# Expert results stored by block and gathered per half batch, in a kernel of two transformer layers on one core

**Trace summary.** The page is one execution under the profiler, slowest core; times in us unless marked ns, Lnnn a source line. Parts: engine busy times, 40 slices in busy tenths (PEclk is TensorE's granted clock), DMA queues, the critical chain, the costliest instruction groups (busy, mean ns, idle before and its releaser), DMA issues.

```text
span 1742.8 us, 39533 instructions
## 1 busy us (share of the span) xinstructions
PE 1457.6 (84%) x15186; PEld 665.6 (38%) x15186; DVE 1256.4 (72%) x2017; ACT 1169.8 (67%) x2373; POOL 380.3 (22%) x429
## 2 busy tenths in 40 slices
PE   5678998999998888649999999899988977889970
PEld 3324443443444355402222222222222223688960
DVE  6787777777786256598999999699979952342354
ACT  7537687777777655408899998699877976534431
POOL 5310000000000256400000001100112330356774
PEclk9869899999999899958999999799999998999985
DMA  4512423224220345310011111011200230567863
GB/s 144 192 55 82 145 87 132 104 100 154 83 98 18 100 120 158 119 63 8 33 45 41 37 46 57 21 40 38 68 24 26 71 107 26 149 174 225 249 194 97
DMA packets 126188, 162.37 MB, mean 93 GB/s; under 512 B 14998, under 2 KB 97562, under 8 KB 125744
## 3 DMA queue, kind: packets, MB, share of 16 engines
q1 hardware_dynamic: 115888, 134.62, 24.7%
q0 software_dynamic: 10112, 25.23, 3.8%
HBM read 90.95 MB, written 74.63 MB: 95 GB/s over the span
## 4 chain that ended last, share of the span: by engine, by line
PE 19%; DVE 18%; DMA 11%; issue 9%; ACT 4%; POOL 3%; SPq 1%; ACTq 0%; POOLq 0%; DVEq 0%
DVE row_max L636 14%; DMA sorted_in<-v_all,slots 8%; PE bank L603 6%; PE banks L579 4%; PE banks L547 2%; PE banks L1462 2%; PE banks L1452 2%; ACT probs L690 2%; DMA qk_parts<-parts 1%; POOL pair_out L1254 1%; DVE probs L1795 1%; PE banks L1407 0%; PE banks L334 0%; PE banks L1420 0%; DMA pair_out<-k_work,pairs 0%
## 5 line engine op out<-in xcount | busy, mean ns | idle before, releaser
L636 DVE TENSOR_REDUCE row_max<-banks 128x2 f32<-128x1024 f32 (+3 forms) x896 | 939.3, 1104 | 140.5 <-PE banks L553 74.9
L690 ACT ACTIVATE probs<-banks 128x512 f32<-128x512 f32 (+3 forms) x1792 | 879.9, 551 | 212.2 <-PE banks L579 109.0
L603 PE MATMUL bank<-probs,v_ones 128*32 128x256 f32 (+3 forms) x7168 | 540.7, 379 | 19.8 <-ACT o_sums L701 16.8
L579 PE MATMUL banks<-q_work,k_work 51*128 51x512 bf16 (+3 forms) x1792 | 387.4, 375 | 60.5 <-DMA q_work<-max_T 43.2
L547 PE MATMUL banks<-k_work,q_work 48*128 48x512 bf16 (+3 forms) x1792 | 367.7, 383 | 78.9 <-DVE row_max L636 61.6
L579 PEld LDWEIGHTS banks<-q_work,k_work 51*128 51x128 bf16 x1792 | 102.6, 93 | 432.2 <-ACT probs L690 322.3
L729 POOL DMA_DIRECT2D heads_out<-o_sums x64 | 35.6, 557 | 1024.9 <-ACT o_sums L701 1024.9
L603 PEld LDWEIGHTS bank<-probs,v_ones 128*32 128x32 f32 x7168 | 148.1, 110 | 257.3 <-ACT probs L690 184.2
L547 PEld LDWEIGHTS banks<-k_work,q_work 48*128 48x128 bf16 x1792 | 95.4, 96 | 145.8 <-DVE row_max L636 111.0
L2023 ACT ACTIVATE rope<-banks,expert 128x256 f32<-128x256 f32 x184 | 71.6, 474 | 99.4 <-PE banks L1452 97.2
L1462 PE MATMUL banks<-expert,rope 128*128 128x128 f32 x736 | 93.5, 282 | 9.9 <-ACT rope L2023 9.9
(11 more groups left out here) (200 smaller groups left out, 1165.8 us busy)
## 6 DMA issues: line engine op xcount, KB each, us to landing
expert<-expert_rows SPq DMA_DIRECT2D x46, 578.0 KB, 4.2
sorted_in<-front SPq DMA_DIRECT2D x32, 516.0 KB, 5.6
qk_parts<-parts SPq DMA_DIRECT2D x64, 256.0 KB, 3.4
heads_out<-o_sums POOLq DMA_DIRECT2D x64, 256.0 KB, 4.7
q_work<-qk_parts SPq DMA_DIRECT2D x64, 128.0 KB
k_work<-qk_parts SPq DMA_DIRECT2D x64, 128.0 KB
parts<-sorted_in SPq DMA_DIRECT2D x46, 129.0 KB, 3.6
q_work<-qk_parts SPq DMA_DIRECT2D x64, 64.0 KB
```

The costliest lines, as they stand in the source:

```text
L579: last = pe.matmul(to[par][:, 0:G - c0], k[r:r + M1, pair, kt * P:(kt + 1) * P], q[r:r + M1, pair, qh * G + c0:(qh + 1) * G], start=True, ...
L603: last = pe.matmul(bank[7][32 * j:32 * j + 32, c0 + part * w:c0 + (part + 1) * w], v_ones[i % QB][:, kt, j, :], prob_slots[:, (e + j) % RI ...
L636: dve.tensor_reduce(row_max[:, qt, 2 * pair:2 * pair + 2, kh], self.buf_of("chunk", g, c)[:, :, 0:width], AX.X, ALU.max).then_inc(s["chunk ...
L690: act.activation(prob_slots[:, e % RING, 0:width], banks46[:, e % EXP_BANKS, 0:width], ACT.Exp, scale=SCALE).then_inc(s["exps"], 1)
```

**Timings so far.**

- time, median of 3: 1740.66 us (1740.58 to 1741.68)
- profiled execution, its own time: 1744.65 us
- its span: 1742.8 us
- busy share of the span: PE, DVE, ACT, POOL: 84%, 72%, 67%, 22%
- mean granted TensorE clock: 0.918 of full speed
- row scatters (`sorted_in<-v_all,slots`, POOL), x64: 62.7 us busy, 100.4 us idle just before them
- last group of attention, expert blocks, tail: about 1444 to 1488, 1488 to 1698, 1698 to 1743 us of the span

**Task.**

```python
x = x + attn_layer(layernorm(x), ...)            # 16 heads of 8, causal, then a GELU MLP
# second layer, on layernorm(x):
x1 = _layernorm(x + attn_out, g1, be1)           # full attention, 16 heads of 8
gate_logits = x1 @ Wg + bg                       # 8 experts
topk_p, topk_i = jax.lax.top_k(softmax(gate_logits), 2)
topk_p = topk_p / jnp.sum(topk_p, axis=-1, keepdims=True)
h = gelu(x1 @ W1[e] + b1[e])                     # 128 -> 512, for the chosen experts e
y = h @ W2[e] + b2[e]                            # 512 -> 128
out = x + _layernorm(x1 + sum_e topk_p[e] * y[e], g2, be2)
```

**Change tried.** Each block's result is stored by SyncE as it stands (`store_y`), to a tensor `ys_d` per section. When all 23 blocks of a section are stored, Pool gathers, for each half batch, the rows of its four tiles and two choices, eight indirect DMAs of 128 rows, straight into the tile that the weighted sum reads; sums, roots and finishes are put at other blocks. Section 0 places its rows by block from the start, section 1 keeps its regions and gets gather addresses from `place`. The 129th column, the pair numbers, and the Pool work of the last finishes go. The third batch's ranks and row numbers are made in the last attention group and behind it, ahead of the first block, and TensorE waits for them there. The first rows are loaded after the last group's row maxima in SyncE's order, five blocks ahead instead of four.

```diff
-SLOTS = REGION * SIDES * P
-RD = D + 1
-FILL_RUN, FILL_ROWS = 8, SLOTS // P
-UNUSED = 1.0e6
+SLOTS = BLOCKS * SIDES * P
+FILL_RUN = 8
...
-X_BUFS = 5
-PLACES = BLOCKS * SIDES
+X_BUFS = 6
 KEPT = 12
 LANES = 4
 ON_WAY = (1, 2, 2)
-GIVEN_FIRST = 4
+GATHERED = (2, LANES)
...
+RANKS_LATE = 26
+BANKED = {(SORT_GROUP, RANKS_UNIT): ("ranks", 0), (NG - 1, RANKS_LATE): ("ranks", 1)}
...
-        pair_d = nc.dram_tensor("pair_out", [TOPK * T, D], F32, kind="Internal").ap()
+        xs_d = [nc.dram_tensor(f"sorted_in{i}", [n, D], F32, kind="Internal").ap() for i, n in enumerate((SLOTS, REGION * SIDES * P))]
+        ys_d = [nc.dram_tensor(f"sorted_out{i}", [SLOTS, D], F32, kind="Internal").ap() for i in range(SECTIONS)]
...
-                        pe.wait_ge(end["slots"], 1)
+                        pe.wait_ge(end["slots"], g + 1)
...
-        LOAD_AT, COMBINE_AT, MOMENTS_LATE = (11, 12, 14, 16), (13, 15, 17, 19), (14, 16, 18, 20)
-        NORMAL_AT, FINISH_AT, OUT_AT = (15, 17, 19, 21), (16, 18, 20, 22), (17, 19, 21, 22)
-        ROOT_AT = (8, 11, 14, 17)
-        RANKS_FIRST, ROWS_FROM = 1, BLOCKS - 3
+        LOAD_AT, COMBINE_AT, MOMENTS_LATE = (4, 8, 12, 16), (7, 11, 15, 19), (8, 12, 16, 20)
+        NORMAL_AT, FINISH_AT, OUT_AT = (12, 17, 21, 22), (13, 18, 22, 22), (14, 19, BLOCKS, BLOCKS)
+        ROWS_FROM, ROWS_LATE = BLOCKS - 3, (2, 2, 1)
...
             def load_rows(m):
                 section, j = divmod(m, BLOCKS)
-                sp.wait_ge(end["blocks"], section + 1)
                 if j == 0:
                     wait_lanes(sp, scatter_number(section * (STAGES - 1), TOPK * (TILES if section else ST) - 1))
                 if m >= X_BUFS:
                     sp.wait_ge(end["xsT"], m - X_BUFS + 1)
-                which = sp.value_load(block_row[0:1, section, j:j + 1], min_val=0, max_val=REGION - 1)
                 rows = xs_d[section].rearrange("(n k p) d -> n p k d", k=SIDES, p=P)
-                sp.dma_start(xs_in[:, m % X_BUFS, :, :], rows[bass.ds(which, 1), :, :, :].rearrange("o p k d -> (o p) k d")
-                             ).then_inc(xs_here[m % X_BUFS], 16)
-
-            def load_pairs(q, k):
-                n = HALVES * q + k
-                section = q // JOINED
-                wait_lanes(sp, given_number(BLOCKS * (section + 1) - 1, SIDES - 1))
-                if n >= SETS:
-                    sp.wait_ge(end["sum"], GT * (n - SETS + 1))
-                at = q * TILES + k * GT
-                rows = pair_d.rearrange("(i t p) d -> i p t d", i=TOPK, p=P)
-                for i in range(TOPK):
-                    sp.dma_start(y_picked[:, n % SETS, i, :, :], rows[i, :, at:at + GT, :]).then_inc(picked_up[n % SETS], 16)
+                if section:
+                    sp.wait_ge(end["blocks"], section + 1)
+                    which = sp.value_load(block_row[0:1, j:j + 1], min_val=0, max_val=REGION - 1)
+                    src = rows[bass.ds(which, 1), :, :, :].rearrange("o p k d -> (o p) k d")
+                else:
+                    src = rows[j, :, :, :]
+                sp.dma_start(xs_in[:, m % X_BUFS, :, :], src).then_inc(xs_here[m % X_BUFS], 16)
+
+            def store_y(m):
+                section, j = divmod(m, BLOCKS)
+                sp.wait_ge(end["y"], m + 1)
+                to = ys_d[section].rearrange("(n k p) d -> n p k d", k=SIDES, p=P)[j, :, :, :]
+                sp.dma_start(to, y_of(m)).then_inc(y_out[section], 16)
...
+            def load_after(i):
+                if i == NG - 2:
                     for m in range(X_BUFS - 1):
                         load_rows(m)
 
-            attend[2].sp(sp, before=load_ahead)
+            attend[2].sp(sp, between=load_after, before=load_ahead)
             attend[2].load_sums(sp, B - 1)
...
                         if j + X_BUFS - 1 < BLOCKS:
                             load_rows(m + X_BUFS - 1)
-                        if j == ROWS_FROM:
-                            load_rows(BLOCKS)
                         if j >= ROWS_FROM:
-                            load_rows(BLOCKS + 1 + j - ROWS_FROM)
+                            n0 = BLOCKS + sum(ROWS_LATE[0:j - ROWS_FROM])
+                            for n in range(n0, n0 + ROWS_LATE[j - ROWS_FROM]):
+                                load_rows(n)
                     elif m + X_BUFS - 1 < SECTIONS * BLOCKS:
                         load_rows(m + X_BUFS - 1)
+                    if m:
+                        store_y(m - 1)
                     if section:
                         for h in range(HALVES * JOINED):
                             q, k = divmod(HALVES * JOINED * (section - 1) + h, HALVES)
                             if j == OUT_AT[h]:
                                 store_out(q, k)
                             if j == LOAD_AT[h]:
-                                load_pairs(q, k)
                                 load_x(q, k)
+            store_y(SECTIONS * BLOCKS - 1)
             for h in range(SETS):
...
+                if OUT_AT[h] == BLOCKS:
+                    store_out(*divmod(h, HALVES))
+            for h in range(SETS):
                 load_x(*divmod(HALVES * (B - JOINED) + h, HALVES))
             for h in range(SETS):
...
-            def name_rows(stage, i):
-                a, b = STAGE_TILES[stage]
-                at = (TILES * JOINED if stage else 0) + a
-                if i == 0:
+            def scatter(stage, first, last):
+                a, _ = STAGE_TILES[stage]
+                section = 1 if stage else 0
+                if first == a:
                     pool.wait_ge(end["slots"], stage + 1)
-                    pool.wait_ge(end["x1"], HALVES * (at + b - a) // TILES)
                     if stage == 0:
                         pool.wait_ge(zeroed, 16 * len(fills))
-                        pool.wait_ge(end["counted"], 6)
+                for tile in range(first, last):
+                    if tile % GT == 0:
+                        pool.wait_ge(end["x1"], HALVES * JOINED * section + tile // GT + 1)
+                    for i in range(TOPK):
+                        n = scatter_number(stage, TOPK * (tile - a) + i)
+                        landed(n - ON_WAY[stage])
+                        pool.indirect_dma_start(xs_d[section], bass.IndirectOffsetOnAxis(slots[:, section, i, tile:tile + 1], 0),
+                                                x1_rows[:, ST * section + tile, :], None).then_inc(lane_out[n % LANES], 16)
+
+            def gather(n):
+                section, h = divmod(n, SETS)
+                if h == 0:
+                    pool.wait_ge(y_out[section], 16 * BLOCKS)
+                    if section:
+                        pool.wait_ge(end["placed"], 1)
+                if section:
+                    pool.wait_ge(end["sum"], GT * (n - SETS + 1))
                 else:
-                    wait_lanes(pool, scatter_number(stage, b - a - 1))
-                pool.tensor_tensor(x1_rows[:, at:at + b - a, D], token_f[:, at:at + b - a], shift[:, i, 0:b - a],
-                                   ALU.add).then_inc(end["named"], 1)
-                pool.wait_ge(end["named"], TOPK * stage + i + 1)
-
-            def scatter(stage, i, first, last):
-                a, b = STAGE_TILES[stage]
-                section = 1 if stage else 0
-                for tile in range(a + first, a + last):
-                    n = scatter_number(stage, (b - a) * i + tile - a)
-                    landed(n - ON_WAY[stage])
-                    pool.indirect_dma_start(xs_d[section], bass.IndirectOffsetOnAxis(slots[:, section, i, tile:tile + 1], 0),
-                                            x1_rows[:, ST * section + tile, :], None).then_inc(lane_out[n % LANES], 16)
-
-            def give_out(m):
-                pool.wait_ge(end["y"], m + 1)
-                for side in range(SIDES):
-                    n = given_number(m, side)
-                    landed(n - LANES)
-                    pool.indirect_dma_start(pair_d, bass.IndirectOffsetOnAxis(pairs[:, m, side:side + 1], 0),
-                                            y_of(m)[:, side, :], None, bounds_check=TOPK * T - 1, oob_is_err=False
-                                            ).then_inc(lane_out[n % LANES], 16)
+                    pool.wait_ge(attend[2].s["values"], NG * attend[2].nv)
+                for g in range(GT):
+                    for i in range(TOPK):
+                        at = gather_number(n, TOPK * g + i)
+                        landed(at - GATHERED[section])
+                        tile = GT * h + g
+                        place = places[:, i, tile:tile + 1] if section else slots[:, 0, i, tile:tile + 1]
+                        pool.indirect_dma_start(y_picked[:, h, i, g, :], None, ys_d[section], bass.IndirectOffsetOnAxis(place, 0)
+                                                ).then_inc(lane_out[at % LANES], 16)
 
             def tail_root(q, k):
...
             attend[2].pool(pool, fronts)
-            name_rows(1, 0)
-            scatter(1, 0, 0, TILES)
```

(164 more changed lines are left out.)

27 lines of the change are left out of this document (5 added, 22 removed).

**Estimate beforehand.** TensorE was taken to bound the expert blocks, apart from its waits, and Pool and VectorE the tail. 17 us saved against 18 us added, with some VectorE relief, gave 1739 us, range 1728 to 1752.

**After the run.** Run time stayed within half a per cent, up by 0.46%.

| | before | after |
|---|---|---|
| time, median | 1741.99 us (1730.14 to 1751.74, 30 runs) | 1749.75 us (1740.49 to 1762.73, 30 runs) |
| ratio | | 1.0046, 95% interval 1.0028 to 1.0063 |
| profiled execution: time, span | 1744.65, 1742.8 us | 1743.05, 1741.3 us |

The change makes the kernel 0.46% slower, about 8 us. The totals of two traces can't settle a difference of 8 us. What they can settle is the length of a stage: where one differs by several us in every pair of traces, that is the change.

What follows compares the result with a forecast made beforehand.

Steps and rivals of the forecast that it cites:

- the way to the other side: First section's gathers over 2 us each under weight loads; fourth sum at block 19 holds TensorE; 1749 us; chance of slower 0.36.
- 17 us saved up to the last result: Last attention group and expert blocks together: the last result should come about 17 us earlier, at 1681.
- 18 us added behind it: From the last result to the end: about 63 us instead of 45.2 us, 18 us more.
- some relief for VectorE at the first blocks: First expert blocks: VectorE has less to do, a gain given no size.
- the tail: After the last result: store 3.5 us, 32 indirect DMAs 41, roots 4, landing 3, end 12; about 63 us.
- The last attention group: Before the expert blocks: the 17.29 us wait for row maxima goes, but Pool's scaling lets only about 9 us come back.
- The blocks: Expert blocks: waits for rows and ScalarE shrink, against about 5 us lost to the fourth batch's roots.
- the predicted 1681 us: End of the expert blocks: the time of the last result, about 17 us earlier than before.
- One more row block ahead: Expert blocks: loading rows one block further ahead removes most of the 4.9 us wait for rows.
- The fourth batch's roots behind 16 scatters: Expert blocks: these roots stand behind all 16 scatters of the third batch, costing about 5 us.
- The 9.9 us wait for ScalarE: Expert blocks: down products waited for final norms with roots between Pool's scatters; about half, and some waits around it, should go.

**Why the prediction was partly right, and wrong in its sum.**

The forecast was 1739 us and slightly faster, with 1749 us named as the way to the other side. Measured were 1749.75 us against 1741.99 us, 0.46% slower (0.28 to 0.63%). Where the gain in the forecast came from matters: its terms were 17 us saved up to the last result and 18 us added behind it, which is 1 us slower than before. That it said 1739 us rested on "some relief for VectorE at the first blocks", to which it gave no size, and none lasted: from the first up product to the fourth result it took 23.8 us before, and 23.9 and 24.9 us after.

**The main cause of the slowdown is the tail.** With the results stored by block, no gather of the second half can start before the last block is stored, and Pool then issues 32 indirect DMAs of 128 rows one after the other. The stretch from the last result to the end went from 45.2 us to 62.3 us in both traces of the new kernel, 17 us. With 16 of the 32 gathers left out it was 41.5 us and the kernel 18.5 us faster. The kernel before with the later row load alone points to the same stage: it took 1727.46 us when the kernel after took 1746.28 us, 18.8 us less, and the only stage that differs clearly between their traces is the tail, 44.8 us against 62.3 us. The prediction had the tail at 63 us and 18 us more, from the 1.29 us at which Pool issued its scatters before: right in mechanism and size. Its parts were off a little both ways: 2.6 us for the store instead of 3.5, 45.8 us from the first gather to the last sum instead of 48, 13.9 us from there to the end instead of 12. The last of these hides two changes that were not foreseen: VectorE was done 8.8 us after that sum began, where it had taken 11.2 us before, but from there to the end of the span it took 5.2 us instead of 2.6 us. Why the end takes longer is open.

**The last attention group: right.** TensorE waited 17.29 us there for row maxima that stood behind a row load in SyncE's queue. The prediction expected 9 us of them back, as the next product waits for Pool's work behind the same scatters. It does, for 4.3 us, and the stretch from the last scatter to the first expert block went from 55.4 us to 46.3 and 45.8 us. Moving the row load alone, in the kernel before, shortened it by 8.0 us and made that kernel 0.84% faster (0.67 to 1.02%). The scatters' own stretch is also shorter in every trace with the rows loaded late (97.3 to 98.3 us) than in the two with the rows loaded early (100.7 and 100.2 us), about 3 us. That was not foreseen, and why it is so stays open.

**The blocks: this is the step that failed.** The prediction let them give back 8 us of 17: the wait for rows gone, half of the 9.9 us wait for ScalarE and more gone, 5 us lost to the fourth batch's roots. They gave nothing that can be seen: 208.5 us from the first up product to the last result before, 206.2 and 211.9 us after. That the last result still came near the predicted 1681 us (1679.0 and 1682.2 us) is luck: the first scatter happened to start 3.8 and 6.1 us earlier in these two traces than in that of before, and the scatters took 3 us less. Counted from the first scatter, the last result came 14.8 and 9.3 us earlier, not 17. Term by term:

- One more row block ahead saved nothing. Section one's fifth block no longer waited 3.2 us for its rows, but 4.1 us for its weights. Both come from SyncE's queue, behind the same wait for the last batch's reciprocals, and only the row load was moved up. The term, most of 4.9 us, should have been zero.
- The fourth batch's roots behind 16 scatters: predicted 5 us. With the roots put back between the scatters, section one took 106.0 us instead of 109.2 and 112.1 us, and the kernel had the time of the kernel before (ratio 0.9998, 0.9978 to 1.0018). So they cost 3 to 6 us: right.
- The 9.9 us wait for ScalarE vanished altogether, more than predicted. But the new sums wait for gathers. In the tail Pool issued one per 1.25 us, with four on the way and the DMA engines busy for 33% of the time, and a gather landed 2.5 us after its issue (median). In the second section, with two on the way beside the weight loads, the DMA engines were busy for 83% of the time, a gather landed after 4.3 us, and Pool issued one per 2.2 us (the 32 of the first section started over 69.3 us, two roots between them included). Two on the way at 4.3 us each make just that pace; whether four on the way would have gone faster was not run. VectorE stood 10.0 us in front of three sums, the rows of the next block stood behind, and TensorE idled 8.2 us in the second section for it. With half of these gathers left out, no pause was left and the second section shrank from 97.0 and 99.8 us to 85.0 us; it had taken 99.5 us before. So about 14 us could be had there, and the gathers took 12 to 15 us back. The pauses also cost clock: TensorE's mean granted clock in this section was 0.96 with all gathers and 1.00 with half of them.

The last of these is the mechanism that the prediction gave to the strongest other way, at "over 2 us each", though it named only the fourth sum, at block 19, and the sums at blocks 7 and 11 waited as well. The rows showed the pace already: the 64 scatters before took 62.7 us busy and 100.4 us idle, 2.5 us each. The term was sized for the wait that goes and not for the one that comes.

The sum by stages, with the mean of the two traces after: scatters -3.3 us, to the first block -9.4 us, blocks +0.6 us, tail +17.1 us: about +5 us. The measured +7.8 us has an interval of 4.9 to 11 us, so this accounts for it at its lower end only, and nothing shown accounts for more. The point at which the first scatter starts varies by 13 us between traces of kernels that do nearly the same until then (1320.3 to 1333.0 us), and that spread is why the profiled execution alone looked like a gain of 1.5 us: 3.8 us less up to the first scatter, 2.3 us more from there on.

Another cause was thought of and fell: that what the earlier start wins is lost in the blocks as such, since their weights come no earlier. In the kernel before with only the row load moved, the blocks took 209.6 us against 208.5 and the gain stayed.

The Trainium skill, page "DMA: Bandwidth & Descriptors", section "Anatomy of one DMA — SWDGE (gpsimd) path", gives a DMA issued by GpSimd a fixed cost near 2.0 us, mostly for completion. The trace agrees in the tail, where a gather of 64 KB landed 2.5 us after its issue (median; 2.4 us at the least). Beside the weight loads it does not: there the median was 4.3 us, and the longest 5.4 us.

**What to carry to other kernels.**

Work that consumes a result block by block hides behind the blocks; the same work in a form that needs all of them is paid in full at the end, at the issuing engine's pace (here 32 gathers at 1.25 us). Count the instructions that stand behind the last block, times the pace that the trace shows. When a load is moved ahead to remove a wait, look at what else the same instruction waits for, and which of it stands in the same queue. And an in-order engine that both consumes slow transfers and feeds the bounding engine passes on each late landing, so price the new wait with the pace of transfers in that stage, not in a quiet one. Try the parts of a change by themselves: here the later row load alone made the kernel 0.84% faster, and the whole change 0.46% slower.

**What the runs showed of the hardware.**

In the kernel before, VectorE's second half of a weighted sum (four 128x128 operations with two tensor inputs) took 3.22 us the two times that Pool ran tensor operations beside it in the tail, and 1.14 us the two times that it did not:

```profile
1724.24 3.22 DVE L1795 SCALAR_TENSOR_TENSOR probs<-probs,pw 128x128 f32<-128x128 f32 x4
...
1724.61 1.37 POOL L1312 TENSOR_TENSOR probs<-probs,ln_rows 128x512 f32<-128x512 f32 x1
...
1726.06 1.26 POOL L1314 TENSOR_TENSOR probs<-probs 128x512 f32<-128x512 f32 x1
```

The kernel after does this finish on VectorE, and all its four such sums in the tail took 1.14 us. The Trainium skill, page "SBUF — State Buffer", section "SBUF: two separate sides", says that VectorE and GpSimd share a port pair as an exclusive lock, and that a VectorE operation with two SBUF inputs and a GpSimd operation that reads SBUF wait out each other's instruction. The 2.08 us more beside 2.6 us of Pool's work fit it. Beside Pool's indirect DMAs, which fill most of the same tail, nothing of the kind shows.
